# The load of x moved to the head of one DMA queue, the load of cond to the head of another

## The chip, the cores and the metric

The kernel runs on one core of a Trainium2 chip. The metric is the device time of one execution in microseconds; a time given for a kernel is the median of several runs. All times inside the profile count from the start of the profiled span.

## The reference

2048 tokens of 256 values pass through a rotation and then a mixture of eight experts, each token through one of them. Cut to what matters:

```python
# x: (8, 256, 256); q_left is the input cond, (8, 64); q_right (4, 64); spectral_gate 64 values
x_filtered = ifft(fft(x_quat, axis=1) * spectral_gate, axis=1).real      # gate doesn't depend on the position: a scale
x_rotated  = hamilton(normalize(q_left), hamilton(x_filtered, conj(normalize(q_right))))
logits = x_rotated @ router_w + router_b
top1   = argmax(softmax(logits))
for i in range(8):
    a, g = split(x_rotated @ w1[i] + b1[i])
    y    = (a * sigmoid(g)) @ w2[i] + b2[i]
    out += where(top1 == i, y, 0)
result = x + out
```

Of `q_left` the product takes the first four rows; its norm goes over all eight.

## The kernel before, in words

The kernel is written engine by engine; each engine runs its own list of instructions in order, and semaphores join the lists.

The loads of the opening stage stand on two hardware DMA queues. SyncE issues the load of `cond` into the first eight rows of `q_rows` (line 301), then the four quarters of `x` into `arena` (line 304, 512 KB each, one semaphore for each quarter), then the first biases (line 305) and the first expert's weights (lines 309 and 313). ScalarE issues `q_right` into rows 8 to 11 of `q_rows` (line 504), `gate` into row 12 (line 505), the router weights (line 506) and four small loads of the router bias (line 509). The three loads of `q_rows` count on one semaphore, `q_loaded`, and VectorE waits for all three (line 627, for 48) before it copies `q_rows` into `q_rep` (line 629).

TensorE opens with five keep-warm products on zeros (line 926), then waits for `q_rep` and spreads it over the partitions (line 955), runs five more keep-warm products, and goes to the transposes of x (line 967): eight groups of four, two groups to a quarter of x. Group f waits for quarter f // 2 of x and, from the fifth group on, for an earlier evacuation of its PSUM bank by ScalarE (line 517). Behind the fifth group stands a product of the router weights with the first rotation matrix (line 975). VectorE computes the rotation from the spread values in a long chain of small operations (lines 637 to 693), and writes two matrices for each of two forms: `rot_t`, for line 975, and `rot`, for the rotation of x.

After the transposes come the logits (line 983), the choice of the expert and each token's rank (VectorE, lines 730 to 771), and beside them the rotation of x (line 1002), whose rows are stored to memory in eight stores (line 331). GpSimd waits for these stores and for the indices and gathers the rows of the first expert (line 417). Then eight expert tiles follow, each with a first product (lines 1101 to 1106), a gate and a second product (lines 1121 to 1123); the rows of the next expert are gathered and its weights loaded meanwhile.

Of the kernel before, what the change touches and what calls it, by code (L numbers as in the profile page):

```python
# [5 lines left out]
def adaln_moe_ffn_kernel(nc, x, cond, q_right, gate, router_w, router_b, w1, b1, w2, b2, out):  # L6
# [57 lines left out]
    with ctx:  # L64
        def sb(name, cols, dt=F32, rows=P):
            return ctx.enter_context(nc.sbuf_tensor(name, [rows, cols], dt))
# [4 lines left out]
        def sem(name):  # L71
            return ctx.enter_context(nc.semaphore(name))
# [48 lines left out]
        q_rows = sb("q_rows", QD, rows=13)  # L121
# [65 lines left out]
        q_loaded = sem("q_loaded")  # L187
# [81 lines left out]
        def load_last(eng):  # L269
            return eng.value_load(ctrl[0:1, 0:1], min_val=NE - 1, max_val=TAB - 1)  # L270
# [21 lines left out]
        def spare_expert(eng, i):  # L292
            return f_expert(eng.value_load(ctrl[0:1, 1 + i:2 + i], min_val=0, max_val=127))
# [4 lines left out]

        @block.sync
        def _(sp):  # L300
            sp.dma_start(q_rows[0:8, :], cond).then_inc(q_loaded, 16)
            xv = x_flat.rearrange("(p n) d -> p n d", p=P)
            for g in range(4):
                sp.dma_start(x_tok[:, 4 * g:4 * g + 4, :], xv[:, 4 * g:4 * g + 4, :]).then_inc(x_loaded[g], 16)
            sp.dma_start(b1_rows[:, :], b1.rearrange("e (c f) -> (e c) f", f=P)).then_inc(b1_loaded, 16)

            def load_w1(e, k):

                sp.dma_start(w1_raw[:, k * 2 * HID:(k + 1) * 2 * HID], w1_v[e, k]).then_inc(w1_loaded[k], 16)

            def load_w2(e, h):
                dst = w2_raw[:, h * UNIT:(h + 1) * UNIT].rearrange("p (c d) -> p c d", d=DIM)
                sp.dma_start(dst, w2_v[e, h]).then_inc(w2_loaded[h], 16)

            def load_tile(i, e):

                for u in range(W1U):
                    sp.wait_ge(w1_split[u], i)
                for k in range(KH):
                    load_w1(e, k)  # L320
                for h in range(W2U):
                    sp.wait_ge(w2_split, i)
                    load_w2(e, h)

            for k in range(KH):
                load_w1(0, k)
            x_rows_v = x_rows.rearrange("(p n) d -> p n d", p=P)
            load_w2(0, 0)
            for b in range(NB // 2):
                sp.wait_ge(x_rot_done, b + 1)  # L330
                sp.dma_start(x_rows_v[:, 2 * b:2 * b + 2, :], x_rot[:, 2 * b:2 * b + 2, :]).then_inc(x_rows_written, 16)
            load_w2(0, 1)
            for s in range(NSUB):
                sp.wait_ge(gathered[s], 16)
            sp.dma_start(b2_all[:, :], b2.rearrange("e d -> (e d)").partition_broadcast(P)).then_inc(b2_loaded, 16)
            for e in range(1, NE):
                load_tile(e, e)

            sp.wait_ge(ctrl_ready, 1)
            last_tile = load_last(sp)  # L340
            for i in range(NE, TAB):
                with sp.If(last_tile >= i):
                    load_tile(i, spare_expert(sp, i))
# [157 lines left out]

        @block.scalar
        def _(act):
            act.dma_start(q_rows[8:12, :], q_right).then_inc(q_loaded, 16)
            act.dma_start(q_rows[12:13, :], gate.rearrange("a b c j -> (a b c) j")).then_inc(q_loaded, 16)
            act.dma_start(wr[:, :], router_w.rearrange("(m k) e -> m (k e)", k=KH)).then_inc(wr_loaded, 16)
# [692 lines left out]
```

## Time and profile before

| | us |
|---|---|
| Median of 3 runs | 214.46 |
| Lowest and highest of the runs | 213.79, 215.54 |
| The profiled execution, its own time | 216.16 |
| Span of its profile | 214.40 |

The profiled execution is one more execution of the same program. Its time is longer than its span by what lies around the span on the device. Durations and moments in the rows below are those of this one execution.

### The profile page before, as it was taken

To read this page: it belongs to the slowest core of one execution; us is meant where nothing else is said; L and a number is where in the kernel's file an instruction comes from. 1 tells how busy PE (TensorE), PEld (TensorE's weight loads), DVE (VectorE), ACT (ScalarE), POOL (GpSimd) and SP (SyncE) were. 2 spreads that over 40 slices of the span, in tenths; PEclk is the share of its full clock that TensorE was granted. 3 is DMA by queue.
4 is the path that set the end of the run, shared out by engine and by line. 5 is a ranking of instruction groups with operands and counts; after the bars stand their busy time and mean duration, and the time that the engine had idled before them with its cause. 6 is when DMAs were issued, how large, how long until landed. Compare 5 with 4: busy or idle time off the path is not lost.

```text
span 214.4 us, 4367 instructions
## 1 busy us (share of the span) xinstructions
PE 202.3 (94%) x1512; PEld 190.4 (89%) x1513; DVE 158.1 (74%) x308; ACT 122.5 (57%) x206; POOL 126.3 (59%) x163
## 2 busy tenths in 40 slices
PE   7999649999999999999999999999999999999991
PEld 3778524999999999999999999899999999999991
DVE  4929924789846997398889879993998479874950
ACT  2445851484918574567684867564949175736620
POOL 6003377772600878378778878887487817820851
PEclk9999996999999999999999999999999999999999
DMA  5994845769755173957398559928745691820011
GB/s 150 367 367 170 279 131 145 256 223 322 250 174 241 49 256 78 323 161 253 77 343 262 173 171 337 264 75 231 307 139 163 195 297 65 254 44 0 25 40 37
DMA packets 17540, 41.26 MB, mean 192 GB/s; under 512 B 2920, under 2 KB 11241, under 8 KB 15338
## 3 DMA queue, kind: packets, MB, share of 16 engines
q1 hardware_dynamic: 12784, 30.48, 40.0%
q0 software_dynamic: 4512, 10.50, 19.2%
q14 instruction: 19, 0.16, 0.2%
q8 instruction: 7, 0.11, 0.2%
q10 hardware_dynamic: 218, 0.01, 0.1%
HBM read 36.78 MB, written 6.03 MB: 200 GB/s over the span
## 4 chain that ended last, share of the span: by engine, by line
PE 75%; DVE 12%; issue 5%; DMA 4%; ACT 2%; SPq 1%; POOL 0%; DVEq 0%; ACTq 0%
PE y_ps L1121 9%; PE y_ps L1122 9%; PE y_ps L1123 9%; PE g_ps L1101 7%; PE g_ps L1106 7%; PE g_ps L1102 7%; PE a_ps L1102 7%; PE a_ps L1106 7%; PE a_ps L1101 7%; DMA arena<-in_x_dram 4%; PE y_ps L931 3%; DVE arena L821 3%; DVE work L740 2%; DVE u_lo L827 2%; DVE w_lo L717 1%
## 5 line engine op out<-in xcount | busy, mean ns | idle before, releaser
L438 POOL DMA_INDIRECT out_dram<-y_out,s_idx x30 | 43.9, 1465 | 42.5 <-DVE y_out L850 31.7
L573 ACT ACTIVATE arena<-g_ps,b_t 128x384 f32<-128x384 f32 (+1 forms) x64 | 34.5, 539 | 46.6 <-PE g_ps L1106 46.6
L821 DVE SCALAR_TENSOR_TENSOR arena<-a_ps,b_t,arena 128x384 f32<-128x384 f32 (+1 forms) x64 | 36.2, 566 | 29.7 <-PE a_ps L1106 26.9
L1121 PE MATMUL y_ps<-w_hi,u_hi 128*128 128x256 f32 x168 | 48.6, 289 | 0.2
L1122 PE MATMUL y_ps<-w_lo,u_hi 128*128 128x256 f32 x168 | 47.5, 283 | 0.0
L1123 PE MATMUL y_ps<-w_hi,u_lo 128*128 128x256 f32 x168 | 47.4, 282 | 0.0
L429 POOL DMA_INDIRECT y_out<-in_x_dram,g_idx x32 | 40.5, 1266 | 9.8 <-issue 9.4
L417 POOL DMA_INDIRECT xg<-x_rows,g_idx x32 | 34.4, 1076 | 16.6 <-issue 9.1
L712 DVE TENSOR_TENSOR w_lo<-w_raw,w_hi 128x1024 fp32r<-128x1024 f32 x32 | 37.3, 1222 | 4.9 <-DMA xg<-x_rows,g_idx 3.7
L579 ACT ACTIVATE u_hi<-arena 128x384 fp32r<-128x384 f32 (+1 forms) x64 | 30.7, 480 | 15.5 <-DVE arena L821 15.5
L1101 PE MATMUL g_ps<-xr_hi,w_hi 128*128 128x256 f32 (+3 forms) x128 | 36.9, 301 | 0.1
L1102 PE MATMUL g_ps<-xr_hi,w_lo 128*128 128x256 f32 (+3 forms) x128 | 36.6, 299 | 0.0
L1102 PE MATMUL a_ps<-xr_hi,w_lo 128*128 128x256 f32 (+3 forms) x128 | 36.6, 299 | 0.0
L1101 PE MATMUL a_ps<-xr_hi,w_hi 128*128 128x256 f32 (+3 forms) x128 | 36.5, 299 | 0.0
L827 DVE TENSOR_TENSOR u_lo<-arena,u_hi 128x384 fp32r<-128x384 f32 (+1 forms) x64 | 32.2, 503 | 1.1 <-ACT u_hi L579 0.5
L1121 PEld LDWEIGHTS y_ps<-w_hi,u_hi 128*128 128x128 f32 x168 | 32.1, 191 | 0.9 <-DVE u_lo L827 0.6
L1122 PEld LDWEIGHTS y_ps<-w_lo,u_hi 128*128 128x128 f32 x168 | 32.2, 191 | 0.0
L1123 PEld LDWEIGHTS y_ps<-w_hi,u_lo 128*128 128x128 f32 x168 | 32.2, 191 | 0.0
L526 ACT ACTIVATE w_hi<-w_raw 128x1024 fp32r<-128x1024 f32 x32 | 31.2, 1059 | 0.0
L1106 PE MATMUL g_ps<-xr_lo,w_hi 128*128 128x256 f32 (+3 forms) x128 | 28.2, 300 | 0.0
L1106 PE MATMUL a_ps<-xr_lo,w_hi 128*128 128x256 f32 (+3 forms) x128 | 27.8, 299 | 0.0
L1101 PEld LDWEIGHTS g_ps<-xr_hi,w_hi 128*128 128x128 f32 x128 | 24.2, 189 | 0.9 <-issue 0.7
(167 smaller groups left out, 296.7 us busy)
## 6 DMA issues: line engine op xcount, KB each, us to landing
w_raw<-in_L_ffn_w_dram SPq DMA_DIRECT2D x16, 1024.0 KB, 7.8
w_raw<-in_L_ffn_w_dram SPq DMA_DIRECT2D x16, 512.0 KB, 5.0
arena<-in_x_dram SPq DMA_DIRECT2D x4, 512.0 KB, 6.5
x_rows<-arena SPq DMA_DIRECT2D x8, 256.0 KB, 2.7
b_all<-in_L_ffn_b_dram SPq DMA_DIRECT2D x1, 1024.0 KB, 5.1
xg<-x_rows,g_idx POOLq DMA_INDIRECT x32, 6.3
y_out<-in_x_dram,g_idx POOLq DMA_INDIRECT x32, 4.0
out_dram<-y_out,s_idx POOLq DMA_INDIRECT x30, 3.6
```

The costliest lines, as they stand in the source:

```text
L429: nc.gpsimd.indirect_dma_start(out=y_out[i % YB][:, s * DIM:(s + 1) * DIM], out_offset=None, in_=x_flat, in_offset=bass.IndirectOffsetOnAx ...
L438: nc.gpsimd.indirect_dma_start(out=out_flat, out_offset=bass.IndirectOffsetOnAxis(ap=s_idx[:, i * NSUB + s:i * NSUB + s + 1], axis=0), in_ ...
L573: nc.scalar.activation(sig[:, c % SIG_RING, 0:n], pair[c % RING][1][:, 0:n], ACT.Sigmoid, bias=b1_t[:, bass.ds(e * (2 * NC) + (NC + c), 1) ...
L712: V.tensor_tensor(unit_of(w1_lo, u), raw_unit(u), unit_of(w1_hi[:, :].bitcast(F32), u), ALU.subtract)\
L821: V.scalar_tensor_tensor(u32[:, c % (8 - SIG_RING), 0:n], pair[c % RING][0][:, 0:n], b1_t[:, bass.ds(e * (2 * NC) + c, 1)], sig[:, c % SIG ...
L827: V.tensor_tensor(u_lo[:, at:at + n], u32[:, c % (8 - SIG_RING), 0:n], u_hi[:, at:at + n].bitcast(F32), ALU.subtract).then_inc(u_lo_done[c ...
L1101: T.matmul(dst, w_part(w1_hi, k), xh, start=(k == 0), stop=False)
L1102: T.matmul(dst, w_part(w1_lo, k), xh, start=False, stop=False)
L1106: last = T.matmul(dst, w_part(w1_hi, k), xr_lo[:, k * ITEM:k * ITEM + n], start=False, stop=(k == KH - 1))
L1121: T.matmul(dst, u_hi[:, uv], w2_hi[:, wv], start=first, stop=False)
L1122: T.matmul(dst, u_hi[:, uv], w2_lo[:, wv], start=False, stop=False)
L1123: last = T.matmul(dst, u_lo[:, uv], w2_hi[:, wv], start=False, stop=final)
```

## The change

The load of `cond` is taken from the head of SyncE's queue and put at the head of ScalarE's. The four loads of x become the first on SyncE's queue; `q_right`, `gate`, the router weights and the router bias follow `cond` on ScalarE's. The semaphores and every wait stay as they are.

```diff
         @block.sync
         def _(sp):
-            sp.dma_start(q_rows[0:8, :], cond).then_inc(q_loaded, 16)
             xv = x_flat.rearrange("(p n) d -> p n d", p=P)
             for g in range(4):
                 sp.dma_start(x_tok[:, 4 * g:4 * g + 4, :], xv[:, 4 * g:4 * g + 4, :]).then_inc(x_loaded[g], 16)
...
         @block.scalar
         def _(act):
+            act.dma_start(q_rows[0:8, :], cond).then_inc(q_loaded, 16)
             act.dma_start(q_rows[8:12, :], q_right).then_inc(q_loaded, 16)
             act.dma_start(q_rows[12:13, :], gate.rearrange("a b c j -> (a b c) j")).then_inc(q_loaded, 16)
             act.dma_start(wr[:, :], router_w.rearrange("(m k) e -> m (k e)", k=KH)).then_inc(wr_loaded, 16)
```

## Rows read from the trace of the kernel before

**Rows 1.** The page: busy time by engine, and the chain's shares.

```profile
PE 202.3 (94%) x1512; PEld 190.4 (89%) x1513; DVE 158.1 (74%) x308; ACT 122.5 (57%) x206; POOL 126.3 (59%) x163
...
PE 75%; DVE 12%; issue 5%; DMA 4%; ACT 2%; SPq 1%; POOL 0%; DVEq 0%; ACTq 0%
```

**Rows 2.** Chain that ended last, its first 13 us: start, length, what.

```profile
2.16 7.92 DMA arena<-in_x_dram
10.08 0.14 issue
10.22 0.72 PE a_ps L967 x4
...
12.32 0.48 PE g_ps L967 x4
```

**Rows 3.** Timeline, GpSimd's first gather: start, length, instruction, idle before and releaser.

```profile
27.29 1.25 POOL L417 DMA_INDIRECT xg<-x_rows,g_idx  x1 [3.29 <-DMA x_rows<-arena]
```

**Rows 4.** Timeline, DMA issues of both queues, 0 to 2 us.

```profile
0.80 0.56 ACTq L504 DMA_DIRECT2D q_rows<-in_L_cond_q_right_dram  x1
...
0.81 0.40 SPq L301 DMA_DIRECT2D q_rows<-in_cond_dram  x1
...
1.27 2.74 SPq L304 DMA_DIRECT2D arena<-in_x_dram  x4
...
1.40 0.24 ACTq L505 DMA_DIRECT2D q_rows<-_cond_spectral_gate_dram  x1
...
1.67 0.38 ACTq L506 DMA_DIRECT2D wr<-in_L_ffn_router_w_dram  x1
```

**Rows 5.** DMA, 2.20 to 2.30: queue (q1 SyncE's, q10 ScalarE's), packets, MB, share.

```profile
q1 hardware_dynamic: 1, 0.00, 26.8%
q10 hardware_dynamic: 2, 0.00, 1.5%
```

**Rows 6.** Timeline of the engines, 1.5 to 10.2 us.

```profile
1.51 2.31 PE L926 MATMUL y_ps<-still 128*128 128x512 bf16 x5 [1.51 <-DVE still L623]
...
2.61 0.48 DVE L629 COPY b_all<-q_rows 13x128 f32<-13x128 f32 x2 [0.16 <-DMA q_rows<-_cond_spectral_gate_dram]
...
3.76 1.03 PE L955 MATMUL y_ps<-ident,b_all 13*128 13x16 f32 x4
...
5.75 0.20 ACT L515 ACTIVATE nrm<-nrm 128x4 f32<-128x4 f32 x1 [0.99 <-DVE nrm L644]
...
6.83 1.06 PE L967 MATMUL a_ps<-ident,arena 128*128 128x128 f32 x4
...
8.53 0.76 PE L967 MATMUL a_ps<-ident,arena 128*128 128x128 f32 x4
...
9.13 0.64 PE L967 MATMUL g_ps<-ident,arena 128*128 128x128 f32 x4
...
9.51 0.49 DVE L693 TENSOR_TENSOR b_all<-mask_j,coef_t 128x128 f32<-128x128 f32 x2
...
10.19 0.56 PEld L967 LDWEIGHTS a_ps<-ident,arena 128*128 128x128 f32 x4 [0.61 <-ACT x_t L517]
```

**Rows 7.** Line 304, the four loads of x: issue to landing.

```profile
DMA to landing us min/median/max: 4.3/6.5/7.9
```

**Rows 8.** DMA issues, 1.70 to 1.90, the second quarter: count, KB, us to landing.

```profile
arena<-in_x_dram SPq DMA_DIRECT2D x1, 512.0 KB, 5.2
```

**Rows 9.** DMA, 2.30 to 4.35: all packets, then by queue.

```profile
DMA packets 107, 0.43 MB, mean 212 GB/s; under 512 B 1, under 2 KB 1, under 8 KB 107
...
q1 hardware_dynamic: 107, 0.43, 88.3%
```

**Rows 10.** DMA, 4.35 to 5.30: ScalarE's queue.

```profile
q10 hardware_dynamic: 144, 0.01, 9.7%
```

**Rows 11.** DMA issues of the whole span, the router weights: KB, us to landing.

```profile
wr<-in_L_ffn_router_w_dram ACTq DMA_DIRECT2D x1, 8.0 KB, 4.1
```

**Rows 12.** DMA, 5.68 to 5.98: ScalarE's queue.

```profile
q10 hardware_dynamic: 59, 0.00, 11.1%
```

## The prediction

> **What bounds the kernel now.** I read the page's busy shares first, then the chain that ended last. TensorE is busy 94% of the span and holds 75% of the chain: once the eight expert tiles run, they run at its pace [rows 1]. No load that the change touches stands there, so the change can only shift the moment at which the tiles begin. The start of the chain says what sets that moment: one long DMA piece of 7.92 us (the third quarter of x, landed at 10.08), then the transposes of that quarter at 10.22, and behind them the last transposes and, at 12.80, the logits [rows 2]. From there the chain goes through the ranks to the rotated rows: GpSimd's first gather waits for their store [rows 3]. No piece of this way has a fixed time of its own, so I carry a shift at 12.80 through to the end one for one.
>
> There is a second chain beside it, not on the path today but close: the three loads of q_rows, the copies at line 629, the spreading product at line 955, five keep-warm products and then, on the same in-order engine, the transposes of x. The question is which of the two lets TensorE go last.
>
> **Part one: x earlier on SyncE's queue.** One issue ahead of x is removed; x starts at 0.81, where the load of cond started, instead of 1.27 [rows 4], so each quarter is issued 0.46 us earlier. The first data of x came 1.0 us after its issue (one x packet before 2.30 [rows 5]), so they now come at about 1.8. The third quarter would land at 10.08 - 0.46 = 9.62. What that is worth is bounded by what is late next: the group of transposes before it starts at 9.13 [rows 6] and a group takes 0.48 by then (the one at 12.32 [rows 2]), so TensorE is free at 9.61; the weight load of 10.19 shows the same 0.61 of idle ahead of it [rows 6]. Gain: 10.22 less 9.76 (9.62 and the same 0.14 of issue), 0.46 us, if nothing else moves. The last quarter of x keeps its place: of the four landing times the ends are 4.3 and 7.9 and the median 6.5 [rows 7], the second quarter took 5.2 [rows 8], which leaves some 7.8 for the fourth (an estimate), and it moves by 0.46 too. The bias and weight loads behind x on SyncE also move earlier; the first tile's products come far behind them, so I cost that at nothing.
>
> **Part two: cond on ScalarE's queue, and everything behind it later.** One issue is added ahead of q_right, gate, the router weights and the four bias loads. Its price lies between 0.24 (one row, line 505) and 0.56 (first on that queue, line 504). The first place's surcharge moves to cond, so q_right takes gate's old place at about 1.4, and gate starts 0.27 (0.24 and the gap behind it) to 0.59 later than before, at 1.7 to 2.0 [rows 4]. ScalarE's own first work on a result sits idle for 0.99 ahead of it (line 515 at 5.75 [rows 6]), so the issue itself is covered on that engine.
>
> What decides is how long these small loads take once x is flowing. Before, gate's two packets went through at 2.2 to 2.3, beside the very first x packet [rows 5], and line 629 started at 2.61 [rows 6]. The router weights, issued only 0.27 behind gate, show the other outcome: between 2.30 and 4.35 all 107 packets are of SyncE's queue and not one is of ScalarE's [rows 9]; all 144 packets of the router weights (128 rows and 16 completions) pass between 4.35 and 5.30 [rows 10], which is when the first quarter of x ends, engine by engine (128 packets and 16 completions; 107 of them are through at 4.35); they landed 4.1 us after the issue [rows 11]. So a small load that comes to an engine behind a quarter of x waits until that engine has done its share of it. The Trainium skill, "DMA: Bandwidth & Descriptors", section "Queues, rings and completion order", states such a rule: a DMA engine takes turns among its queues and empties a whole packet of one before it goes on to the next. On this the trace agrees.
>
> With the change, x's first data come at about 1.8 and cond's, issued at the same moment, too; cond may go either way. But data followed gate's issue (1.40) by 0.85, so q_right and gate arrive between 2.2 and 2.9, behind x on the engines that they use. They pass when the first quarter ends there: 4.35 - 0.46 = 3.89 at the earliest, 5.30 - 0.46 = 4.84 at the latest. I take 4.1, near the early end, because q_right has four rows and gate one, so they need a few engines and not all sixteen. From gate's packet (2.25) to line 629 (2.61) it took 0.36. So line 629 starts at 4.46 (4.2 to 5.2) instead of 2.61, 1.85 later (1.6 to 2.6).
>
> **What hides of it.** The two copies took 0.48 and ended at 3.09; TensorE's five keep-warm products held line 955 until 3.76 [rows 6]. That cover is 0.67, less some 0.1 for the hand-over between the engines, so 0.6. What remains is 1.25 us (1.0 to 2.0). From line 955 to the first transposes there are 3.07 us of in-order work (3.76 to 6.83), which move whole: the transposes start at 8.08. The four groups ahead of the third quarter take 9.61 - 6.83 = 2.78, so the fifth can start at 10.86 against 10.22. The slack of 0.61 in front of it is eaten, and x's landing (9.62) is no longer what is waited for. VectorE's chain to the rotation moves by 1.25 as well: its first matrix, ready at 10.00 (9.51 and 0.49 [rows 6]), is ready at 11.25, and the fifth group, 0.72 long, ends at about 11.6: no further wait.
>
> **Sum.** +1.25 - 0.61 = +0.64 us at the fifth group (0.4 to 1.4), and from there to the end. On the profiled execution, whose time is 216.16 with 1.76 around its span of 214.40, that gives 216.80. That execution lies 0.8% above the median of the runs shown, so I carry the difference over to the median: 214.46 + 0.64 = **215.1** (214.8 to 215.9).
>
> **The rivals.** (a) *The small loads aren't held up.* If they come to their few engines before x does, line 629 starts at 2.61 plus 0.27 to 0.59, the copies end by 3.36 to 3.68, and the keep-warm products hide it all. Then part one alone counts: 214.46 - 0.46 = 214.0, not slower than before. For it: gate did slip through beside x [rows 5]. Against it: the gap of 2 us in the packets of ScalarE's queue [rows 9]. The Trainium skill, same page, section "Issuing engines are not separate DMA queues", puts the use of a second issuing engine at the issue time that it saves; by that alone the sum is this rival's.
>
> (b) *One turn for each load.* If an engine gives ScalarE's queue one load a turn, gate passes only after the second quarter of x too. The four bias loads followed the second quarter from 5.68 on [rows 12]; less 0.46 that is 5.22, plus 0.36 it is 5.6, so line 629 is 3.0 late, and 3.0 - 0.6 - 0.6 = 1.8 makes 216.3. Against it: 59 packets of those four loads passed within 0.30 us [rows 12], so what waits is emptied together. For it, the section first named, read strictly as one packet of a queue a turn, would give this.
>
> (c) *TensorE stays at its slower pace, and the change costs over 1%.* The first two groups of transposes take 0.85 each (8.53 less 6.83, halved), the third 0.60, the last 0.48 [rows 2, 6]. Now TensorE stands idle from some 3.8, where the first keep-warm products end, to 5.0. If that keeps it slow through the last group, groups three to eight cost 0.25, 0.37, 0.13 and three times 0.37 more, 1.9 in all, and with the 0.64 it makes 217.0. It decides once the pace has not risen by the fifth group; if only groups three and four are slow, it is +0.62, 215.7, and stays inside the forecast. For it: the pace rose only at 8.5, after some 7 us of nearly unbroken work. Against it: from 5.0 on the engine is as busy as it was ahead of that rise.
>
> **How the numbers follow.** The forecast 0.50, (a) 0.22, (b) 0.12, (c) 0.11, anything else 0.05. The range leaves out (c) and the tail of (b) and takes in (a), with the scatter of the runs shown below it: 213.6 to 216.6. A measurement of this kernel tells about 1% from no change, so the bounds are 212.3 and 216.6. Slower by more: (c) and a little of (b), 0.13. Faster by more: nothing here reaches it, 0.02. Within: 0.85.
>
> **What would show it.** In the profile after: x's issue at 0.81; no packet of ScalarE's queue between some 2.0 and 3.8; line 629 at 4.2 to 5.2, released by a load of q_rows, and line 955 right behind it; the first transposes near 8.1; no wait for x ahead of the fifth group; the logits near 13.4. Line 629 before 3.3 makes the forecast wrong and (a) right; past 5.4 it is (b); groups of 0.85 past the fourth show (c). If all this holds and the time still doesn't follow, the shift was lost on the way to the first gather.

## The result and the profile after

| | us |
|---|---|
| Before, median of 29 runs (lowest, highest) | 214.29 (213.62, 215.96) |
| After, median of 29 runs (lowest, highest) | 216.41 (215.23, 218.68) |
| Ratio after to before, 95% interval | 1.0099 [1.0078, 1.012] |
| Profiled execution of after, its span | 216.38, 214.7 |

The change costs 2.1 us, about 1%, where 0.64 was forecast. All ratios below leave disturbed executions out, so a ratio can be nearer to 1 than the two medians beside it.

The page of after first, busy times and then the chain's shares by engine. TensorE is as busy as before (202.5 us against 202.3 [rows 1]): no work was added, the start is later. Its share of the chain is smaller (52%), but this share differs between executions of one kernel: a second profile of after has 72%, and two more of before have 80% and 61%. So I read the opening of the chain and not its shares.

```profile
PE 202.5 (94%) x1512; PEld 190.3 (89%) x1513; DVE 158.1 (74%) x308; ACT 122.6 (57%) x206; POOL 129.0 (60%) x163
...
PE 52%; POOL 19%; DVE 9%; DMA 9%; issue 8%; ACT 1%; ACTq 0%; DVEq 0%; POOLq 0%
```

The chain of after, start, length, what. In place of the third quarter of x, which opened it before [rows 2], stands the load of `gate`: 4.13 us from its issue to the copy at line 629. From there the old second chain, copies, spreading product, keep-warm and transposes, is the path, without a gap up to the logits.

```profile
1.73 4.13 DMA q_rows<-_cond_spectral_gate_dram
5.88 0.36 DVE b_all L629 x2
6.38 1.00 PE y_ps L955 x4
...
15.25 1.00 PE a_ps L983 x16
```

The timeline of after, start, length, instruction, and in brackets the idle time before it with its releaser. Its first four lines answer to [rows 4], the others to [rows 6] and [rows 3].

```profile
0.81 0.60 ACTq L503 DMA_DIRECT2D q_rows<-in_cond_dram  x1
0.81 2.96 SPq L303 DMA_DIRECT2D arena<-in_x_dram  x4
1.44 0.26 ACTq L504 DMA_DIRECT2D q_rows<-in_L_cond_q_right_dram  x1
1.73 0.29 ACTq L505 DMA_DIRECT2D q_rows<-_cond_spectral_gate_dram  x1
...
5.88 0.35 DVE L629 COPY b_all<-q_rows 13x128 f32<-13x128 f32 x2 [3.43 <-DMA q_rows<-_cond_spectral_gate_dram]
6.38 1.00 PE L955 MATMUL y_ps<-ident,b_all 13*128 13x16 f32 x4 [2.55 <-DVE b_all L629]
...
9.42 1.06 PE L967 MATMUL a_ps<-ident,arena 128*128 128x128 f32 x4
...
12.76 0.63 PE L967 MATMUL a_ps<-ident,arena 128*128 128x128 f32 x4
...
15.18 1.07 PE L983 MATMUL a_ps<-x_t,wr_rot 128*32 128x256 f32 x16
...
29.98 1.25 POOL L416 DMA_INDIRECT xg<-x_rows,g_idx  x1 [3.52 <-DMA x_rows<-arena]
...
38.16 0.38 PE L1101 MATMUL g_ps<-xr_hi,w_hi 128*128 128x320 f32 x1 [0.27 <-issue]
```

`gate` is issued 0.33 us later than before (1.73 against 1.40) and used 3.27 later (5.88 against 2.61). The issue isn't the price; the time in the queues is. The packets show where it goes. The rows are those of the windows 1.60 to 2.20 (two rows), 2.20 to 4.20 (one), 4.20 to 4.60 (two), 4.60 to 5.10 (one) and 5.10 to 5.50 (two) of after; columns are queue (q1 SyncE's, q10 ScalarE's), packets, MB, share.

```profile
q1 hardware_dynamic: 13, 0.05, 42.2%
...
q10 hardware_dynamic: 16, 0.00, 2.0%
...
q1 hardware_dynamic: 126, 0.48, 88.7%
...
q1 hardware_dynamic: 42, 0.15, 92.6%
q10 hardware_dynamic: 8, 0.00, 1.7%
...
q1 hardware_dynamic: 52, 0.21, 101.4%
...
q1 hardware_dynamic: 51, 0.17, 106.8%
q10 hardware_dynamic: 3, 0.00, 0.6%
```

Read them with the sizes in hand: `cond` is 8 rows and as many completions, `q_right` 4 and 4, `gate` 1 and 1, a quarter of x 128 and 16. `cond` passes beside the first packets of x. Then for two microseconds ScalarE's queue moves nothing. `q_right` passes at 4.2 to 4.6, when 139 to 181 packets of x are through, about one quarter. `gate`, issued 0.29 behind it, passes at 5.1 to 5.5, when 233 to 284 are through, almost two quarters.

For a typical execution of before I profiled that kernel again (214.0 us); its timeline:

```profile
2.60 0.35 DVE L629 COPY b_all<-q_rows 13x128 f32<-13x128 f32 x2
...
3.76 1.03 PE L955 MATMUL y_ps<-ident,b_all 13*128 13x16 f32 x4
...
10.18 0.63 PE L967 MATMUL a_ps<-ident,arena 128*128 128x128 f32 x4
...
12.60 1.07 PE L983 MATMUL a_ps<-x_t,wr_rot 128*32 128x256 f32 x16
...
36.00 0.38 PE L1101 MATMUL g_ps<-xr_hi,w_hi 128*128 128x320 f32 x1 [0.27 <-issue]
```

After against this: line 955 +2.62, fifth group of transposes +2.58, logits +2.58, first gather (27.33 there) +2.65, first expert product +2.16, median +2.12.

### The profile page after: what moved, and what is told of

Same layout as the page of the kernel before. It is cut to its first block, busy times and chain, and to the rows that moved or that the text cites. A ratio compares the mean times of both kernels' runs of the same rounds, so it can differ in the third digit from the quotient of the medians.

```text
span 214.7 us, 4367 instructions
## 1 busy us (share of the span) xinstructions
PE 202.5 (94%) x1512; PEld 190.3 (89%) x1513; DVE 158.1 (74%) x308; ACT 122.6 (57%) x206; POOL 129.0 (60%) x163
## 4 chain that ended last, share of the span: by engine, by line
PE 52%; POOL 19%; DVE 9%; DMA 9%; issue 8%; ACT 1%; ACTq 0%; DVEq 0%; POOLq 0%
POOL y_out L428 7%; POOL out_dram L437 7%; DMA xg<-x_rows,g_idx 7%; PE y_ps L1121 6%; PE y_ps L1122 6%; PE y_ps L1123 6%; POOL xg L416 5%; PE g_ps L1101 4%; PE g_ps L1106 4%; PE g_ps L1102 4%; PE a_ps L1106 4%; PE a_ps L1102 4%; PE a_ps L1101 4%; PE y_ps L931 3%; DMA q_rows<-_cond_spectral_gate_dram 2%
## 5 line engine op out<-in xcount | busy, mean ns | idle before, releaser
L428 POOL DMA_INDIRECT y_out<-in_x_dram,g_idx x32 | 41.3, 1290 | 9.8 <-issue 9.5
L416 POOL DMA_INDIRECT xg<-x_rows,g_idx x32 | 36.5, 1140 | 14.1 <-issue 9.1
```

Of the source, the lines that this page charges most:

```text
L416: nc.gpsimd.indirect_dma_start(out=xg[:, s * DIM:(s + 1) * DIM], out_offset=None, in_=x_rows, in_offset=bass.IndirectOffsetOnAxis(ap=g_idx ...
L428: nc.gpsimd.indirect_dma_start(out=y_out[i % YB][:, s * DIM:(s + 1) * DIM], out_offset=None, in_=x_flat, in_offset=bass.IndirectOffsetOnAx ...
```

## The experiments

The medians of before in the three sets of runs were 214.11, 214.21 and 214.12. Diffs are against after, if not said otherwise; lines below the edit shift by a few.

**Nobody waits for the small loads.** The three loads land in a spare tile, and VectorE sets `q_rows` to 0.5. That replaces the rotation's inputs, so tokens go to other experts and the total time can't be compared; the opening can.

```diff
-            act.dma_start(q_rows[12:13, :], gate...).then_inc(q_loaded, 16)
+            act.dma_start(q_land[12:13, :], gate...).then_inc(q_loaded, 16)
...
-            dve.wait_ge(q_loaded, 48)
+            V.memset(q_rows[:, :], 0.5).then_inc(q_set, 1)
+            dve.wait_ge(q_set, 1)
```

> Order of the loads as in the changed kernel, but the three small loads land in a spare tile and q_rows is set to 0.5 by VectorE, so nobody waits for them. The rotation then has other values and the tokens go to other experts: only the opening up to the logits is comparable, not the whole time. Theory 1 (all the loss is the wait for q_rows; x itself lands earlier): line 629 at 2.5 to 2.7, line 955 at about 3.8 as before, the fifth group of transposes at 9.7 to 9.9 instead of 10.22, the logits product at about 12.35. Rival (x issued first doesn't land earlier, the start of x is set elsewhere): fifth group at 10.1 to 10.3, logits at 12.8.

Measured 211.4 us in one run. The timeline:

```profile
10.24 0.70 PE L971 MATMUL a_ps<-ident,arena 128*128 128x128 f32 x4
...
12.75 1.07 PE L987 MATMUL a_ps<-x_t,wr_rot 128*32 128x256 f32 x16
```

All of the loss in the opening is gone: the logits start where two profiles of before have them (12.60 and 12.73). So the opening's loss came from this wait alone. No gain of part one appears either: x is issued at 0.81, yet the fifth group is at 10.24, without a wait for x, as in before's second profile (10.18). The third quarter had landed at 8.34; four groups of 0.85 us fill the time from 6.83 on.

**`gate` at the head of SyncE's queue**, so that only `q_right` stands behind x.

```diff
+            sp.dma_start(q_rows[12:13, :], gate...).then_inc(q_loaded, 16)
             xv = x_flat.rearrange("(p n) d -> p n d", p=P)
...
-            act.dma_start(q_rows[12:13, :], gate...).then_inc(q_loaded, 16)
```

> Gate moved from ScalarE's queue to the head of SyncE's; cond and then q_right stay on ScalarE's. Theory 1 (each small load that comes behind x passes with one further quarter of x: q_right with the first, gate with the second): only q_right is left behind x, so line 629 starts at 4.4 to 5.0, the fifth group at 10.9 to 11.5, and the time is 214.9 to 215.6, about 1 us below the changed kernel. Rival 2 (a single row is slow wherever it stands, or the second quarter has to end for anything): line 629 stays at 5.6 to 5.9, 216.2 to 216.8. Rival 3 (q_right gets in ahead of x because x starts later behind gate): line 629 at 2.6 to 3.1, time 213.9 to 214.4.

Median 215.74, ratio 1.0044 [1.0011, 1.0078]. The timeline:

```profile
4.47 0.35 DVE L629 COPY b_all<-q_rows 13x128 f32<-13x128 f32 x2 [2.02 <-DMA q_rows<-in_L_cond_q_right_dram]
4.97 1.00 PE L955 MATMUL y_ps<-ident,b_all 13*128 13x16 f32 x4 [1.14 <-DVE b_all L629]
...
11.33 0.58 PE L975 MATMUL y_ps<-wr,b_all 128*128 128x8 f32 x4 [0.54 <-DVE b_all L693]
```

With one load behind x, line 629 stands at 4.47, within the 4.4 to 5.0 expected. That this is the forecast's 4.46 is in part chance: x is issued at 1.21 here and not at 0.81, and `q_right` passes between 3.08 and 4.12, while 45 to 89 of the first quarter's 128 data packets are through, not behind its end. What the run does show is what the second load in line costs: beside the run below in which x is issued about as late (1.28) and both loads stand behind it, line 629 is 0.6 earlier (5.06 there), and beside after 1.4. TensorE idles 1.14 ahead of line 955 and still does its groups in 0.48 from 8.71 on (8.71, 9.19, 9.67, 10.15). So the fifth group comes at 10.15, earlier than the 10.9 to 11.5 expected. VectorE's rotation ends late instead: line 975 waits 0.54 for it.

**The first quarter of x in four loads of one token each** (128 KB, rows of 1 KB).

```diff
-            for g in range(4):
+            for n in range(4):
+                sp.dma_start(x_tok[:, n:n + 1, :], xv[:, n:n + 1, :]).then_inc(x_loaded[0], 16)
+            for g in range(1, 4):
...
-                pe.wait_ge(x_loaded[f // 2], 16)
+                pe.wait_ge(x_loaded[f // 2], 16 if f >= 2 else 64)
```

> The changed kernel with the first quarter of x cut into four loads of 128 KB. Theory 1 (one small load for each load of x that ends): q_right passes with the first piece, gate with the second, at about 2.5 and 3.1; line 629 at 3.2 to 3.8, line 955 at 3.8 to 4.4, the fifth group at 9.8 to 10.1, and the time 213.8 to 214.3, no slower than before. Rival (a small load waits for bytes of x or for the whole backlog of SyncE's queue, not for one load): line 629 at 4.5 or later, time 215 to 216.5. If the three more issues on SyncE hold up the third quarter, it lands after 9.62 and the gain over before is gone, whatever line 629 does.

Median 214.44, ratio 1.0003 [0.9975, 1.0031]. The timeline:

```profile
3.50 0.54 DVE L631 COPY b_all<-q_rows 13x128 f32<-13x128 f32 x2 [1.05 <-DMA q_rows<-_cond_spectral_gate_dram]
...
10.53 0.58 PE L977 MATMUL y_ps<-wr,b_all 128*128 128x8 f32 x4 [0.44 <-DVE b_all L695]
```

The order of the queues is that of after; only the size of what stands in front differs. Line 629 comes at 3.50 instead of 5.88, line 957 at 4.18, the logits at 12.56, and the whole loss is gone. It is no faster than before: what TensorE gains by faster groups (0.48 from the second on in this execution), it loses again at line 977, where it waits for VectorE's rotation.

**`q_right` and `gate` issued by GpSimd**, on a third queue.

```diff
+            pool.dma_start(q_rows[8:12, :], q_right).then_inc(q_pool, 16)
+            pool.dma_start(q_rows[12:13, :], gate...).then_inc(q_pool, 16)
...
-            dve.wait_ge(q_loaded, 48)
+            dve.wait_ge(q_loaded, 16)
+            dve.wait_ge(q_pool, 32)
```

> q_right and gate issued by GpSimd on its own queue, cond first on ScalarE's, x first on SyncE's. Theory 1a (the data engines themselves make a small load wait for the quarter of x that they are in): q_right and gate pass at 4.2 to 5.3 as they did on ScalarE's queue, line 629 at 4.6 to 5.9, time 215.2 to 216.5. Theory 1b (the wait is ahead of the data engines, in what SyncE's and ScalarE's queues share): a third queue isn't held up, line 629 at 2.8 to 3.6, the copies hidden by the keep-warm products, fifth group at 9.7 to 10.1, time 213.8 to 214.3.

Median 218.43, ratio 1.0176 [1.0106, 1.0246], worse than either theory had it. The timeline:

```profile
2.15 0.57 POOL L349 DMA_DIRECT2D q_rows<-_cond_spectral_gate_dram  x1
...
8.42 0.35 DVE L631 COPY b_all<-q_rows 13x128 f32<-13x128 f32 x2 [5.96 <-DMA q_rows<-_cond_spectral_gate_dram]
```

A queue of its own does not take the two loads past x. In these runs it is the slowest of the three: over 5 us from the last issue to the copy. How much of that is GpSimd's own way of issuing, without x beside it, was not measured.

**One more small load between `q_right` and `gate`**, `gate`'s row into a spare tile. Line 629 then tells whether `gate`'s wait grows with its place in the queue.

```diff
             act.dma_start(q_rows[8:12, :], q_right).then_inc(q_loaded, 16)
+            act.dma_start(q_land[12:13, :], gate...).then_inc(q_spared, 16)
```

> The changed kernel with one more one-row load on ScalarE's queue, into a spare tile, between q_right and gate. Theory 1 (one load of ScalarE's queue passes for each quarter of x that ends): gate now passes behind the third quarter instead of the second, line 629 at 7.3 to 8.3 instead of 5.88, the time 217.6 to 218.7. Rival 2 (what waits is let through together, and gate was late in the changed kernel for a cause of its own, such as its issue): line 629 stays at 5.6 to 6.3, the time 216.2 to 216.9.

Median 217.39, ratio 1.0126 [1.0079, 1.0173]. The timeline:

```profile
6.75 0.35 DVE L633 COPY b_all<-q_rows 13x128 f32<-13x128 f32 x2 [4.30 <-DMA q_rows<-_cond_spectral_gate_dram]
```

The DMA windows 4.20 to 4.60, 5.00 to 5.40 and 6.00 to 6.60 (between them, in 4.60 to 5.00 one packet of this queue, and in 5.40 to 6.00 none):

```profile
q10 hardware_dynamic: 7, 0.00, 1.5%
...
q10 hardware_dynamic: 2, 0.00, 0.4%
...
q10 hardware_dynamic: 14, 0.00, 1.6%
```

One place further back makes `gate` 0.87 us later (6.75 against 5.88): the loads pass one at a time, about a microsecond apart. Both theories' numbers missed: theory 1's line 629 by 0.55 and its time by 0.2, rival 2's by 0.45 and 0.5. The windows speak against rival 2, for the three loads don't go through together. One load for each quarter that ends doesn't fit as it stands either: `gate` passes with 336 to 383 of the 432 packets of three quarters through.

**Part two alone**: `cond` on ScalarE's queue, and a second load of `cond` into a spare tile ahead of x, so that x is issued at 1.28, as before.

```diff
+            sp.dma_start(q_land[0:8, :], cond).then_inc(q_spared, 16)
             xv = x_flat.rearrange("(p n) d -> p n d", p=P)
```

> Part two alone: cond first on ScalarE's queue as in the changed kernel, and a second load of cond, into a spare tile, in its old place ahead of x on SyncE's, so that x is issued at 1.2 to 1.3 as before. Theory 1: q_right, issued at about 1.4, meets the start of x; if it comes behind it, gate passes with the second quarter, line 629 at 5.9 to 6.4, 216.4 to 217.0, the whole loss without the earlier x; if it slips in ahead of x as gate did before, gate passes with the first quarter, line 629 at 4.6 to 5.1, 214.9 to 215.7. Rival (the loss comes from x starting first, not from the order on ScalarE's queue): line 629 at 2.9 to 3.2 and 214.0 to 214.5, as before.

Median 216.29, ratio 1.0086 [1.0035, 1.0137]. The timeline:

```profile
5.06 0.35 DVE L633 COPY b_all<-q_rows 13x128 f32<-13x128 f32 x2 [2.61 <-DMA q_rows<-_cond_spectral_gate_dram]
```

The windows 2.60 to 3.40 and 4.20 to 4.60, ScalarE's queue:

```profile
q10 hardware_dynamic: 8, 0.00, 0.8%
...
q10 hardware_dynamic: 2, 0.00, 0.4%
```

The logits start at 14.57, 1.97 later than in the second profile of before, so most of the loss of the opening comes with the order on ScalarE's queue alone; in the time, the interval allows anything from a third of the loss upwards. x's earlier issue adds 0.82 to line 629 (5.88 against 5.06), and nothing that the medians show. Line 629 fits theory 1's second branch (4.6 to 5.1), the time doesn't (214.9 to 215.7). `q_right` passes here while at most 54 of the first quarter's 144 packets are through (14 by 2.60 and 40 more to 3.40), and `gate` again over a microsecond behind it.

**The keep-warm products all ahead of line 955**, ten instead of five and five. If idle TensorE keeps the transposes slow, this mends it.

```diff
-            keep_warm(early_ps, 5)
+            keep_warm(early_ps, 10)
...
-            keep_warm(early_ps, 5)
```

> The changed kernel with TensorE's second five keep-warm products ahead of line 955 instead of behind it. Theory (the late q_rows acts on the time through the work that stands in order behind line 955, and VectorE's chain to the rotation comes next): line 955 still at about 6.4, the first transposes at 7.4 instead of 9.4, line 975 held by the rotation at about 12.6, the logits at 14.4 to 14.7 instead of 15.25, the time 215.5 to 216.0, still over 1 us above before. Rival (the loss is TensorE's slower pace after standing idle): with TensorE busy to 6 us all groups take 0.48 to 0.6 and the logits come at 13.5 or earlier, 214.3 to 215.0.

Median 217.76 of four runs, ratio 1.0118 [1.0055, 1.018]: no gain over after is shown, where 215.5 to 216.0 was expected. The timeline:

```profile
6.32 1.00 PE L955 MATMUL y_ps<-ident,b_all 13*128 13x16 f32 x4 [0.36 <-DVE b_all L629]
7.26 1.13 PE L966 MATMUL a_ps<-ident,arena 128*128 128x128 f32 x4
...
12.69 0.58 PE L974 MATMUL y_ps<-wr,b_all 128*128 128x8 f32 x4 [1.28 <-DVE b_all L693]
```

TensorE idles only 0.36 us and its first four groups still take 0.85 or more (7.26 to 10.74). So the idle time isn't what makes them slow. VectorE's rotation holds line 974 instead, and the logits start at 14.71, 0.47 earlier than in after. In this execution that was lost later: the window 35 to 38 of this profile (busy times of the engines, then TensorE's granted clock, the third value from the end) shows TensorE at half of full speed, the 1.2 GHz level, behind its gap (busy for only 0.99 of the three microseconds from 30 to 33):

```profile
35.00:38.00 3.00, 3.00 (x8) 1.47 (x7) 1.37 (x2) 0.00 (x0) 2.39 (x3) 0.50 0.38 92
```

In the second profile of before that stretch fell earlier (0.57 in 28 to 31, and 1.00 in 31 to 37); in after it fell in 29 to 35 (0.62, 0.81). Where it falls differs between executions of one kernel, and goes with a difference of 1.0 to 2.3 us: over all the profiles the way from the last index product (line 1040 in after) to the first expert product took 8.7 to 9.5 us or 10.5 to 11.

**The first quarter as two halves of one token and a load of three tokens.** It asks whether small loads in front pay beside an early x.

```diff
-            for g in range(4):
+            for h in range(2):
+                sp.dma_start(x_tok[:, 0, h * P:(h + 1) * P], xv[:, 0, h * P:(h + 1) * P]).then_inc(x_loaded[0], 16)
+            sp.dma_start(x_tok[:, 1:4, :], xv[:, 1:4, :]).then_inc(x_loaded[0], 16)
+            for g in range(1, 4):
...
-                pe.wait_ge(x_loaded[f // 2], 16)
+                pe.wait_ge(x_loaded[f // 2], 16 if f >= 2 else 48)
```

> The changed kernel with the first quarter of x as three loads: two halves of one token for each partition (64 KB each), then the other three tokens. Theory 1: q_right passes with the first, gate with the second, line 629 at 2.7 to 3.3, so the copies are hidden by the keep-warm products again, line 955 at 3.8, the fifth group at 9.7 to 10.4, logits at 12.3 to 12.8, the time 213.6 to 214.3, at or below before. Rival (small loads wait for bytes of x): line 629 at 4.5 or later, 215 or more. If the two more issues on SyncE delay the third quarter beyond 10.08, the gain over before is gone.

Median 215.23, ratio 1.0032 [0.9988, 1.0076]: no gain. Line 629 is hidden again, and line 955 back at 3.76, but the later quarters are issued only from 2.21 on, and x is waited for (the third quarter landed at 10.32, the fifth group came at 10.46). The timeline:

```profile
3.17 0.44 DVE L632 COPY b_all<-q_rows 13x128 f32<-13x128 f32 x2 [0.72 <-DMA q_rows<-_cond_spectral_gate_dram]
...
8.60 0.74 PE L970 MATMUL a_ps<-ident,arena 128*128 128x128 f32 x4 [0.24 <-DMA arena<-in_x_dram]
```

**Before, with x issued 0.33 later**, through a second load of `cond` into a spare tile (diff against before). It sizes x's place on the path.

```diff
             sp.dma_start(q_rows[0:8, :], cond).then_inc(q_loaded, 16)
+            sp.dma_start(q_land[0:8, :], cond).then_inc(q_spared, 16)
```

> The kernel before with a second load of cond, into a spare tile, between cond and x on SyncE's queue, so that x is issued about 0.3 to 0.4 later and the small loads all stay ahead of it. Part one's price, from the other side. Theory (the moment of x is worth what it is earlier or later, one for one): line 629 at 2.6 as before, the third quarter lands 0.3 to 0.4 later, the logits at 13.1 to 13.2, the time 214.4 to 214.7 where before has 214.2. Rival (TensorE's pace, which rises at a moment of its own, covers such a shift): no difference that can be measured, 214.0 to 214.3.

Median 216.12 of 12 runs (213.42 to 217.64), ratio 1.0043 [0.9999, 1.0088], so not clearly slower. The timeline:

```profile
11.38 0.72 PE L971 MATMUL a_ps<-ident,arena 128*128 128x128 f32 x4 [0.84 <-DMA arena<-in_x_dram]
```

Here the fifth group waits for the third quarter of x, which landed at 11.25, 1.2 to 2.1 later than in the three profiles of before (10.08, 9.11, 9.80). That is more than the 0.33 of the first issue, because the third quarter's own issue came at 3.56 instead of 2.16. In every profile the fourth load on SyncE's queue is the one whose issue is long (1.16 to 1.89 us, against 0.28 to 0.44 for the three ahead of it); here the fourth is the second quarter of x, in before the third, in after the last. What holds that issue is open. So x stands on the path of before or close behind it, and a later x delays the opening; for the time that isn't shown.

**Before, twice, and after, once more**, for what differs between executions.

> The kernel before once more, for a second profile: the profiled execution of before took 216.16, near the upper end of its runs. Theory (its stage between the spare index product of line 1040 and the first expert tile was slow by chance, 11.0 us): another execution has the logits at 12.7 to 13.4 again, but the first expert product at 35.3 to 36.5 instead of 37.6, and takes 213.7 to 214.6. Rival (the stage always takes 11 us and the time differs elsewhere): the first product at 37.3 to 37.9 whatever the time.

> As the run ahead of it, a third profile of the kernel before: logits at 12.7 to 13.4, line 629 at 2.6 and line 955 at 3.76 in any case; the first expert product at 35.3 to 36.5 in an execution of 213.7 to 214.6, at 37.3 to 37.9 in one of 215.5 or more.

> The changed kernel once more. Theory 1: line 629 at 5.7 to 6.0 again, logits at 14.7 to 15.4, the first expert product at 37.5 to 39.5, the time 215.7 to 217.5. Rival (gate's late passing was of that one execution): line 629 at 4.4 to 5.0, logits at 13.4 to 14.0, time near 215.

Measured 214.0, 215.94 and 216.79, with the first expert product at 36.00, 37.13 and 37.95. After's opening repeats to the hundredth: line 629 at 5.88, line 955 at 6.38; logits at 14.98 (15.18). Before's second half of the opening varies. In [rows 2] the fifth group came at 10.22, 0.14 behind the third quarter's landing. In the third profile it came at 9.94, again 0.14 behind the landing (9.80), after 0.67 of idle; the timeline puts that wait down to ScalarE's evacuation, but the only one that the group needs was done at 8.48. In the second profile the quarter landed at 9.11 and the group followed the fourth without a wait, at 10.18.

## Why the prediction was right and wrong

**The step that failed** is the one that lets the two small loads go together: "They pass when the first quarter ends there", with 4.1 for both, because "what waits is emptied together". `q_right` passed as said, at 4.2 to 4.6. `gate` passed at 5.1 to 5.5. So line 629 stood at 5.88, outside the 4.2 to 5.2 given and past the 5.4 that I had named as the sign of rival (b). The outcome is (b): its 216.3 against the measured 216.41, at a chance of 0.12 when the forecast, 215.1, had 0.50. The range held the time, by 0.2, because it took in most of (b); the sum inside it, 0.64, was a third of the 2.12 measured.

The evidence that I had set against (b) was the 59 packets of four loads within 0.30 us [rows 12]. Four loads that stood behind the second quarter did pass together; two that stood behind the first did not. What makes the difference is open. The Trainium skill, "DMA: Bandwidth & Descriptors", section "Queues, rings and completion order", says that an engine goes round its queues and empties a whole packet, typically some 9 to 17 descriptors, before it switches. Read as one turn for each load, as (b) read it, it gives the order in after (`q_right` at 4.2 to 4.6, `gate` at 5.1 to 5.5), and the 3.50 with small pieces in front points the same way. The trace doesn't agree in full: with x issued at 1.21 and 1.28 `q_right` passed within the first quarter, and the extra load's run had `gate` pass before the third was through. What is shown behind 512 KB loads is a wait of 0.6 to 1.2 us for each further load, from the last packet of one to the first of the next. In all five profiles with x issued at 0.81 and `q_right` ahead on ScalarE's queue, the second load in line passed at 5.28 to 5.38, while `q_right`'s last packet varied from 4.28 to 4.74; so the second isn't simply spaced from the first. What in the engines sets its moment is open.

**What held.** x was issued at 0.81. No packet of ScalarE's queue passed between 2.2 and 4.2. The cover was as worked out: 3.27 us at line 629 became 2.62 at line 955, so 0.65 was hidden (0.6 was used). The in-order work from line 955 to the transposes took 3.04 (3.07), and the shift of the opening came through to the first gather whole (+2.65).

**What was mis-sized beside it.** The sum took 0.61 of slack off at the fifth group and let the four groups ahead of it take 2.78, as in [rows 2, 6]. In after these four took 3.34 (9.42 to 12.76), because the third and fourth stayed slow too, at 0.86 and 0.78. So against that execution the slack was eaten, and 0.56 of it came back as slower groups; that is the mild form of (c), which the prediction priced at 0.62 and left out of the sum. The second profile of before has the slow groups (3.35) and no slack. Either way the shift there is about 2.55, not 2.0. Some 0.5 of it is missing from the first expert product on (+2.16). The half-speed stretch isn't the reason, for it lies in the same work in both, right behind line 1040 (granted clock 0.57 in 28 to 31 and 0.62 in 29 to 32). The difference arises behind it, where TensorE sits idle for 1.11 in before's second profile and 0.52 in after, with no releaser that the profile shows. I did not separate that from chance. So (b)'s number, too, came out by errors of some half a microsecond that offset each other, which is luck.

**Part one's 0.46** did not appear in the time. With the small loads out of the way, x at 0.81 gave a fifth group at 10.24. The forecast would have had it at 9.76. The reason is TensorE, whose groups of 0.85 fill the time up to there; x itself was not late. The third quarter landed at 8.27 in after, 1.8 earlier than the 10.08 of [rows 2] (0.8 and 1.5 earlier than in the other two profiles of before) and not only 0.46. In before it is the fourth load on SyncE's queue, and its issue takes 1.31; in after it is the third and takes 0.42. The issue in before, then in after, and its way from issue to landing in after:

```profile
2.16 1.31 SPq L304 DMA_DIRECT2D arena<-in_x_dram  x1
...
1.73 0.42 SPq L303 DMA_DIRECT2D arena<-in_x_dram  x1
...
arena<-in_x_dram SPq DMA_DIRECT2D x1, 512.0 KB, 6.5
```

The first quarter, by contrast, landed no earlier. From issue to landing, that quarter alone, in before again (issued at 1.27), in after (0.81) and in before with x later (1.60):

```profile
arena<-in_x_dram SPq DMA_DIRECT2D x1, 512.0 KB, 4.4
```

```profile
arena<-in_x_dram SPq DMA_DIRECT2D x1, 512.0 KB, 4.9
```

```profile
arena<-in_x_dram SPq DMA_DIRECT2D x1, 512.0 KB, 4.1
```

That is 5.67, 5.71 and 5.70: the same landing, whatever the issue. What sets it is open.

**Rival (a)** is excluded by line 629. The Trainium skill, same page, section "Issuing engines are not separate DMA queues", allows a second issuing engine only the sequencer's time, as all these loads run on the same 16 engines. On the sharing the wait behind x agrees; but by issue time alone `gate` would be 0.33 later, and it was 3.27. **Rival (c)** happened in its mild form, as above, but not past the fourth group: the fifth and later ones take their usual time (from 12.76 to the logits at 15.18, 2.42, and 2.42 in before's second profile). Its cause, idle TensorE, is spoken against by three runs: groups of 0.85 with little or no idle time (the keep-warm run and the one where nobody waits), and fast ones behind 1.14 of idle (`gate` on SyncE). How many of the first groups are slow differs in before itself, from one to four in its three profiles.

## What to carry to other kernels

A tiny load that a chain waits for belongs ahead of the bulk loads on every queue, by arrival and not by issue: here 0.33 us of issue turned into 3.27 us of wait as soon as 512 KB loads were in the engines first. If it must stand behind them, try cutting the first bulk load (line 629 at 3.50 instead of 5.88). Where several small loads stand in line, price the case that each has a wait of its own, too, and don't take from one group that went together (here the four bias loads) that the next will. Before a slack or a gain is put into a sum, look whether a second execution of the same kernel shows it.

## What was unexpected of the hardware

- Two loads of 1 KB and 0.25 KB, issued 0.29 us apart on one queue, passed some 0.9 us apart while another queue's 512 KB loads ran; a third in line passed a further microsecond later (line 629 at 4.47, 5.88 and 6.75 with one, two and three behind x; in the first of these x was issued at 1.21, in the others at 0.81).
- The first quarter of x landed at 5.6 to 5.7 when issued at 0.81, 1.27 or 1.60. The third landed at 8.27, 10.08 and 11.25 in the same three kernels. The fourth issue on SyncE's queue took 1.16 to 1.89 us in every profile, so one load more or less ahead of x moves a quarter of x across it.
- The same two small loads issued by GpSimd were in use only at 8.42, 2.5 us later than from ScalarE's queue.
